# First attention: transposes of a head's exponentials start seven steps behind its first scores instead of five, and the exponentials of three heads are kept instead of two

## The diff under test

The step at which transposes begin moves from 5 to 7 behind the scores (the positions of `mix` and of the final steps move with it, since both are counted from `TURN0`), the buffer of exponentials grows from 8 to 12 tiles of 128x512, and the wait that protects it goes one head further back.

```diff
-        pr = sb("l0_p", [P, 2 * LT, L])
+        pr = sb("l0_p", [P, 3 * LT, L])
...
-        TURN0 = LT + 1
+        TURN0 = LT + 3
...
-                    mm = pe_.transpose(ps[:, lt * P:(lt + 1) * P], pr[:, (h * LT + lt) % (2 * LT), s * P:(s + 1) * P],
+                    mm = pe_.transpose(ps[:, lt * P:(lt + 1) * P], pr[:, (h * LT + lt) % (3 * LT), s * P:(s + 1) * P],
...
-                if h >= 2:
-                    act_.wait_ge(sem["turn_mm"], (h - 1) * LT)
-                act_.activation(pr[:, n % (2 * LT), :], nz[:, n % 3, :], ACT.Exp, scale=-1.0,
+                if h >= 3:
+                    act_.wait_ge(sem["turn_mm"], (h - 2) * LT)
+                act_.activation(pr[:, n % (3 * LT), :], nz[:, n % 3, :], ACT.Exp, scale=-1.0,
                                 bias=nmax[:, n:n + 1], accum_out=den[:, n:n + 1]).then_inc(sem["p_ready"], 1)
```

## The program it belongs to

```python
q = hidden_state @ Wq + bq
k = encoder_hidden_state @ Wk + bk
v = encoder_hidden_state @ Wv + bv
q = q.reshape(b, l, KVH, GROUPS, HD).transpose(0, 2, 3, 1, 4)
k = k.reshape(b, s, KVH, HD).transpose(0, 2, 1, 3)
v = v.reshape(b, s, KVH, HD).transpose(0, 2, 1, 3)
scores = jnp.einsum('bkgld,bksd->bkgls', q, k) * scale
scores = scores + encoder_attention_mask[:, :, None, :, :]
attn = jax.nn.softmax(scores, axis=-1)
out = jnp.einsum('bkgls,bksd->bkgld', attn, v)
out = out.transpose(0, 3, 1, 2, 4).reshape(b, l, H)
out = out @ Wo + bo
x = out + hidden_state          # then a layer norm
```

## Baseline

| | |
|---|---|
| median of 3 runs | 4976.54 us (4975.21 to 4978.08) |
| profiled execution, its own time | 4983.43 us |
| span of its trace | 4981.6 us |
| PE busy, whole span | 4045.9 us (81%) |
| DVE busy, whole span | 2905.3 us (58%) |
| ACT busy, whole span | 1520.5 us (31%) |
| first attention, its four items | about 0 to 1020 us of the span |
| mean granted TensorE clock | 0.9 |

### One profiled run, no edit

The page is one execution under the profiler, slowest core; times in us unless marked ns, Lnnn a source line. Parts: engine busy times, 40 slices in busy tenths (PEclk is TensorE's granted clock), DMA queues, the critical chain, the costliest instruction groups (busy, mean ns, idle before and its releaser), DMA issues. The chain is left out here.

```text
span 4981.6 us, 47435 instructions
## 1 busy us (share of the span) xinstructions
PE 4045.9 (81%) x16000; PEld 1878.6 (38%) x16000; DVE 2905.3 (58%) x4588; ACT 1520.5 (31%) x3087; POOL 1447.0 (29%) x1087
## 2 busy tenths in 40 slices
PE   6868686867888787888978787766998998998998
PEld 3434343422333232333333233332543543543453
DVE  4656565638876776767677676931821740650570
ACT  4656565611112111111111111102721631541550
POOL 1010101026745464554555455622002001000100
PEclk9989898987989798888989798878999999999999
DMA  5030404020011010101001010014212211211211
GB/s 127 9 82 9 82 9 82 9 76 18 34 50 45 23 54 33 60 34 60 34 26 60 26 43 34 34 45 161 62 43 80 69 54 64 75 64 48 78 43 68
DMA packets 117514, 262.39 MB, mean 53 GB/s; under 512 B 22528, under 2 KB 76672, under 8 KB 99712
## 3 DMA queue, kind: packets, MB, share of 16 engines
q1 hardware_dynamic: 115664, 254.58, 16.5%
q10 hardware_dynamic: 1584, 4.47, 0.2%
HBM read 215.47 MB, written 43.52 MB: 52 GB/s over the span
## 5 line engine op out<-in xcount | busy, mean ns | idle before, releaser
L1198 POOL TENSOR_TENSOR rw_S<-rw_S,rw_recept 128x512 f32<-128x512 f32 x512 | 698.1, 1370 | 748.4 <-DVE rw_S L964 657.4
L964 DVE TENSOR_TENSOR_SCAN rw_S<-rw_decay,rw_s,rw_kv 128x512 f32<-128x512 f32 x512 | 754.8, 1488 | 9.0
L888 PE MATMUL psum<-rw_xf,rw_w 128*128 128x512 f32 x1280 | 609.6, 624 | 66.1 <-POOL rw_xf L1234 49.0
L277 PE MATMUL psum<-ident,l_p 128*128 128x128 f32 x2048 | 370.5, 291 | 136.0 <-ACT l_p L435 135.2
L435 ACT ACTIVATE l_p<-l_nz,l_nmax 128x512 f32<-128x512 f32 x512 | 366.3, 716 | 141.5 <-DVE l_nmax L371 141.1
L371 DVE CUSTOM_DVE_ANT_0 l_nz<-psum,l_mask 128x512 f32<-128x512 f32 x512 | 341.7, 685 | 106.9 <-PE psum L287 92.3
L888 PEld LDWEIGHTS psum<-rw_xf,rw_w 128*128 128x128 f32 x1280 | 248.9, 200 | 403.2 <-issue 381.3
L1683 POOL TENSOR_TENSOR l_part<-l_part,l_parts 128x512 f32<-128x512 f32 x48 | 55.5, 1156 | 1144.6 <-ACT l_parts L1635 1144.6
L277 PEld LDWEIGHTS psum<-ident,l_p 128*128 128x128 f32 x2048 | 264.3, 146 | 309.3 <-ACT l_p L435 181.7
L1652 ACT ACTIVATE l_p<-l_nz,l_nmax 128x1024 f32<-128x1024 f32 x256 | 294.5, 1151 | 247.4 <-DVE l_nmax L1575 245.7
L958 DVE TENSOR_TENSOR rw_kv<-psum,rw_key 128x1024 f32<-128x1024 f32 x256 | 311.9, 1218 | 41.0 <-PE psum L812 34.3
(11 more groups left out here) (202 smaller groups left out, 6129.5 us busy)
## 6 DMA issues: line engine op xcount, KB each, us to landing
rw_w<-in_rw_w SPq DMA_DIRECT2D x64, 1024.0 KB, 4.8
l_stack<-k_parts SPq DMA_DIRECT2D x384, 64.0 KB, 1.9
l_stack<-in_l_m SPq DMA_DIRECT2D x32, 512.0 KB, 3.5
k_parts<-l_parts SPq DMA_DIRECT2D x36, 384.0 KB, 2.5
q_parts<-l_parts SPq DMA_DIRECT2D x32, 384.0 KB, 3.7
l_qs<-q_parts SPq DMA_DIRECT2D x96, 128.0 KB, 4.4
l_stack<-q_parts SPq DMA_DIRECT2D x384, 32.0 KB, 1.8
rw_xf<-x_scratch SPq DMA_DIRECT2D x8, 1024.0 KB, 6.9
```

Of the source, the lines that this page charges most:

```text
L277: mm = pe_.transpose(ps[:, lt * P:(lt + 1) * P], pr[:, (h * LT + lt) % (2 * LT), s * P:(s + 1) * P], ident[:, :])
L888: mm = pe_.matmul(ps, weight[:, k, m * P:(m + 1) * P], x[:, k, :], start=k == 0, stop=k == CT - 1)
L964: dve_.tensor_tensor_scan(S[:, T % SLOTS, 1:L + 1], side["decay"][:, g, :], kvb[:, T % 2, :], side["s0"][:, g, j:j + 1], ALU.mult, ALU.add ...
L1198: pool_.tensor_tensor(S[:, T % SLOTS, 0:L], S[:, T % SLOTS, 0:L], sides[item % 2]["recept"][:, g, :], ALU.mult).then_inc(sem["rS_ready"], 1)
```

## Forecast, written ahead of the run

It took latency between exponentials and transposes in the first attention as the bound, with no engine full. A gain of 90 us less 5 us for filling and draining left 85 us, giving 4891 us, range 4855 to 4940.

## Timing with the edit

The kernel now needs 2.2% less time.

With the change the kernel takes 4868.54 us (median of 4 runs, 4867.79 to 4868.71), beside 4975.88 us for the kernel before on the same chip (4 runs, 4969.49 to 4978.08): a ratio of 0.9783, 95% interval 0.9770 to 0.9796, or 107 us less. The span of the profiled execution is 4866.7 us against 4981.6 us.

A forecast was written before the change was run, and what follows sets the result against it.

The forecast's parts named there:

- The cause: In the first attention's steps no engine is full; PE loses 135.2 us before transposes, waiting for the same head's last exponential.
- one ring: First attention: transposes wait for exponentials (135.2 us), exponentials for masked scores (141.1 us), late because PE stood still.
- The buffer: First attention: a third head of exponentials keeps them from waiting for transposes in turn; no separate size given.
- The other side: First attention: wait only moves to score banks or negated-score buffers; head stays 5.2 us, total 4985 us; no own chance.
- Gain per head: First attention: a head falls from 5.2 to 4.4 us, a gain of 0.8 us.
- Number of heads: First attention: 28 of 32 heads gain in each of 4 items, 112 x 0.8 = 90 us.
- Filling and draining: Ends of each first-attention item: two more steps cost about 1.3 us per item, together 5 us.
- The next limit: First attention after the change: PE's own work, 4.3 us a head, ACT close behind at 4.0, taking turns.

## Afterwards

### Why the prediction was right

The forecast was 4891 us (4855 to 4940), the time 4868.54 us: faster, for the reason given, with the gain sized at 85 us where 107 were measured.

**The cause: right.** The argument was that no engine is full, that the first transpose of a head waits for an exponential only two steps back, and that this wait and the exponentials' wait for scores are one ring. Before the change PE stood idle 135.2 us in front of the transposes until an exponential was ready. (It stopped 192 times in 128 heads, so not only for a head's last exponential, as the forecast had it: in the stretch that the forecast read, the stop at 388.44 us was for the third one, and a longer one for the last came 1.2 us later.)

```profile
388.44 0.33 PE L277 MATMUL psum<-ident,l_p 128*128 128x128 f32 x1 [0.48 <-ACT l_p L435]
389.63 0.33 PE L277 MATMUL psum<-ident,l_p 128*128 128x128 f32 x1 [0.85 <-ACT l_p L435]
```

With everything left in its place, but each transpose reading the exponentials of the head before, so that they were long ready, the kernel took 4875.2 us beside 4975.1 us. That is the main cause shown: 100 us hung on that one wait. Moving the transposes further still, to nine steps behind, which puts copies and mixes back in their old position within a head's four steps, took 4870.8 us; so what the change brings is distance, and two more steps are enough. (One more step alone was not tried.)

**The buffer: right, and worth less than the lag.** The forecast gave the third head of exponentials the part of keeping them from waiting for transposes in turn. Enlarging the buffer alone changed nothing (4976.7 us). The lag of seven steps with a buffer of two heads took 4894.5 us, and there exponentials waited 49.3 us for transposes. So the lag is 81 us and the third head 26 us on top of it.

**The other side: it came to little.** The forecast's rival was that the wait would only move, to the three banks of scores or the three buffers of negated scores. A part of it did. PE's idle time in front of the scores rose from 29.4 to 43.6 us, and nearly all of the rise lies at the starts of the four items: there PE, which had waited some 3.3 us for the first exponential, now waits as long for VectorE to work off the first scores, as in the second item:

```profile
284.28 0.61 PE L287 MATMUL psum<-l_ks,l_qs 96*128 96x512 bf16 x1 [3.47 <-DVE l_nmax L371]
```

**Gain per head: right.** The forecast was 5.2 us falling to 4.4, by 0.8. Measured over the fourth item: 5.26 falling to 4.44, by 0.82; over its ninth to sixteenth heads alone 5.28 falling to 4.50, by 0.78.

**Number of heads: the term that was mis-sized.** I counted "28 of 32 heads", because "the first heads of each item are held by the loads of the split queries". The trace has no such thing. The wait for the loads is a single one in front of the first scores of each item (four waits, 29.5 us in all, the same before and after), and no later scores wait for a load. The line of the scores in the page before gave that wait's total but not its place; the line view with its count of four would have. And the first heads gain too. In the fourth item the first four heads, counted from the first scores of the first to the first scores of the fifth, took 19.89 us before and 17.32 after, so they gained 2.57 us, or 10 us over four items, which the forecast put at nothing. From there to the last scores the other 28 heads gained 23.55 us, or 94 us over four items, where the forecast had 90.

**Filling and draining: too dear.** I charged 5 us for two more steps at both ends of four items. Filling cost nothing: it is where the first heads gained. The first two heads of the fourth item took 12.10 us before and 9.53 after. Both times the granted clock there was 0.50 and a step with transposes took 1.28 us, and the change moves two such steps out of these heads. The drain, from the last scores to the first matmul of the output projection, grew by 0.35 us in each item, since it lost 1.57 us of waits for the last exponentials while it took on more work. With two steps more again the sum of scores and drain grew by 0.1 us.

Scaled up from the fourth item, the terms are 94 and 10 us less 1, together 103 us, and 102.8 us is what the first attention gave back. The other 4 us between the medians I can't place; between the traces of unchanged later code lie up to 15 us.

**The next limit: right in kind, its size in part luck.** The forecast put the next limit at PE's own work, with ScalarE close behind, the two taking turns because mixes fall in only half of the steps. The windows view of the kernel after, for one head each, shows just that:

```profile
core 0: us, PE busy (x) PEld busy (x) DVE busy (x) ACT busy (x) POOL busy (x), PEclk, DMA share, GB/s
370.52:374.31 3.79, 3.06 (x22) 2.11 (x20) 3.79 (x11) 3.79 (x12) 0.00 (x0) 1.00 0.00 0
374.31:379.23 4.92, 4.92 (x39) 2.43 (x36) 4.13 (x12) 4.88 (x15) 0.00 (x0) 1.00 0.00 0
```

The first head has no mix: it takes 3.79 us, and ScalarE and VectorE are busy in all of it. The next has two mixes: it takes 4.92 us, and PE is busy in all of it. From the item's ninth head on, no head with mixes leaves PE a gap. Of the four heads without mixes in each eight, two are like the one shown; the other two, of 3.38 and 4.43 us, still leave each of the three engines idle for 0.5 to 2.0 us. Means over many heads (PE 91.2 us of 100, 22.5 heads) show neither limit.

The 4.3 us of PE's work a head was too high all the same: in those means it is 4.05 us. The same 2048 transposes were busy 370.5 us before and 323.8 after, so 47 us of what looked like work went away with the stalls. The Trainium skill warns of this in "Perfetto Trace Analysis", section "Identifying the Most-Contended Engine": the busy share of the matmul row is not a good measure of how near TensorE is to its limit, because pipelined matmuls look smaller in the trace. This trace agrees, with those 47 us. The forecast's 4.4 us a head was set a little above the bound of 4.3, by feel for the uneven mixes; that it came out within 0.1 us of the measured pace is in part luck.

How PE waits where ScalarE and VectorE are full is read from the timeline of the kernel after:

```profile
367.40 0.38 PE L287 MATMUL psum<-l_ks,l_qs 96*128 96x512 bf16 x1
367.95 0.68 DVE L371 CUSTOM_DVE_ANT_0 l_nz<-psum,l_mask 128x512 f32<-128x512 f32 x1
368.09 0.42 PEld L277 LDWEIGHTS psum<-ident,l_p 128*128 128x128 f32 x4 [0.69 <-DVE l_pT L351]
368.09 0.66 PE L277 MATMUL psum<-ident,l_p 128*128 128x128 f32 x4 [0.31 <-DVE l_pT L351]
...
368.68 0.72 ACT L435 ACTIVATE l_p<-l_nz,l_nmax 128x512 f32<-128x512 f32 x1 [1.96 <-DVE l_nmax L371]
...
369.40 0.58 ACT L427 ACTIVATE l_pT<-psum 128x512 f32<-128x512 f32 x1
...
370.03 0.42 PEld L277 LDWEIGHTS psum<-ident,l_p 128*128 128x128 f32 x4 [1.24 <-ACT l_pT L427]
370.03 0.66 PE L277 MATMUL psum<-ident,l_p 128*128 128x128 f32 x4 [0.94 <-ACT l_pT L427]
```

PE is now ahead of the copies instead of behind the exponentials: it waits until VectorE (L351) or ScalarE (L427) has emptied one of three transpose banks. The stretch shown begins right behind the normalisation of a group of eight heads, where ScalarE stood still for 1.96 us. A fourth bank or another split of the copies was not tried. As neither ScalarE nor VectorE has a gap of more than 0.04 us in the heads of 3.79 us, a fourth bank would have little to give there; that is argued, not shown.

### What to carry to other kernels

Where no engine is full and each waits for the next in turn, look at the distance in program order between a producer and the consumer that waits for it; adding steps of distance adds no work, and here the ends of the pipeline cost less than a full step each. More distance needed more buffer to be worth all it could be (81 us became 107), and more buffer without distance was worth nothing: make both, and count their waits on both sides. Once the wait was gone (the releaser in front of the consumer is another engine's line), further distance brought nothing.

Before multiplying a gain per unit of the loop by fewer units than the loop has, find the place of the wait that is said to hold the others. And where kinds of units differ, take the busy times of one unit of each kind: here the means over many heads showed no engine full, while in most heads one was.

### What the runs showed of the hardware

The busy time of the same matmuls depends on how they are strung together. A step's four transposes with the scores behind them start 0.66 us apart when they run on end, in the kernel before as in the kernel after, but the transpose that PE had to stop for is shown with 0.33 us for itself alone, twice its share of a group of four that takes 0.66. (The ends of matmuls are modelled in this profile.)

The granted clock of TensorE in the steps, over 100 us each, rose from 0.97 or 0.98 to 1.00 as the waits went. Before the change, where PE kept stopping for exponentials, it fell to 0.50 for short stretches in the midst of the steps, as in the fourth item (columns of the windows view):

```profile
905.80:909.10 3.30, 3.30 (x14) 2.44 (x12) 3.07 (x9) 2.72 (x8) 0.00 (x0) 0.50 0.00 0
909.10:946.70 37.60, 30.96 (x213) 17.35 (x212) 28.48 (x76) 28.48 (x72) 0.00 (x0) 1.00 0.01 1
```

The clock is at most a small part of the gain: the eight heads that took 42.26 us before and 36.00 after held no such stretch. Where PE still has a long wait it falls: in each item PE stands still some 7.3 us for the loads of the queries, and the windows view of the kernel after shows the stretch around the second item's first scores at 0.50, the level of 1.2 GHz:

```profile
268.00:278.00 10.00, 2.69 (x23) 2.25 (x22) 1.29 (x2) 1.90 (x3) 2.31 (x2) 0.87 0.86 134
278.00:288.00 10.00, 6.50 (x20) 3.03 (x19) 6.08 (x18) 7.22 (x19) 7.24 (x6) 0.50 0.79 123
288.00:300.00 12.00, 9.92 (x65) 7.10 (x64) 11.59 (x34) 11.70 (x32) 0.00 (x0) 0.96 0.89 141
```

Four transposes took 1.06 us there and 0.60 us once the clock was back:

```profile
277.59 3.21 PE L287 MATMUL psum<-l_ks,l_qs 96*128 96x512 bf16 x6 [7.31 <-DMA l_qs<-q_parts]
...
287.52 1.06 PE L277 MATMUL psum<-ident,l_p 128*128 128x128 f32 x4
...
289.59 0.60 PE L277 MATMUL psum<-ident,l_p 128*128 128x128 f32 x4
```
